# Attention scores: three-part bf16 products replaced by float32 products on two 64-row tiles, with the token multiplicity as one more row

**Profile.** One profiled execution on the slowest core, in us unless ns is written; L12 is line 12 of the kernel. 1 busy time (PEld: TensorE's weight loads), 2 busy tenths in 40 slices (PEclk: granted clock), 3 DMA queues, 4 the chain that ended last, 5 costly groups with the idle time before them and its releaser, 6 DMA issues.

```text
span 1209.0 us, 18605 instructions
## 1 busy us (share of the span) xinstructions
PE 925.8 (77%) x5720; PEld 534.2 (44%) x5720; DVE 858.5 (71%) x2094; ACT 719.5 (60%) x1308; POOL 556.3 (46%) x556
## 2 busy tenths in 40 slices
PE   1455798988779895888779895888779895988763
PEld 1333354544445453544445453544445453544332
DVE  5223887889569974889569974889559974877824
ACT  4143768666557675666557675576557675666510
POOL 2745723573168515673168514674068614250220
PEclk9857999999989998999989998999989998999955
DMA  2105413440143213330143212440143212430000
GB/s 38 33 6 137 99 29 84 95 91 1 45 99 93 53 29 80 89 90 0 44 106 80 58 29 71 97 90 0 44 98 87 59 25 72 96 89 1 14 8 21
DMA packets 73301, 71.92 MB, mean 59 GB/s; under 512 B 44075, under 2 KB 65048, under 8 KB 73240
## 3 DMA queue, kind: packets, MB, share of 16 engines
q1 hardware_dynamic: 68344, 68.23, 23.8%
q0 software_dynamic: 4896, 3.05, 1.7%
HBM read 9.65 MB, written 4.97 MB: 12 GB/s over the span
## 4 chain that ended last, share of the span: by engine, by line
PE 26%; DVE 21%; POOL 20%; issue 19%; SPq 6%; ACT 4%; DMA 2%; DVEq 1%; POOLq 0%; ACTq 0%
DVE negmax L1074 12%; PE slot L1542 9%; POOL rows_flat L552 7%; SPq L397 6%; PE o_acc L1555 5%; PE slot L1439 4%; PE slot L1432 3%; ACT e_flat L858 3%; POOL rows_flat L563 2%; POOL qparts L606 2%; DVE qparts L1143 2%; PE slot L1426 2%; PE slot L1590 2%; DMA ks<-kparts 1%; DVE s_txt L1086 1%
## 5 line engine op out<-in xcount | busy, mean ns | idle before, releaser
L1074 DVE TENSOR_REDUCE negmax<-slot 123x1 f32<-123x861 f32 x448 | 467.2, 1048 | 204.6 <-PE slot L1542 185.9
L858 ACT ACTIVATE e_flat<-slot,negmax 123x861 f32<-123x861 f32 x448 | 437.0, 976 | 289.0 <-DVE negmax L1074 286.2
L1542 PE MATMUL slot<-ks,qs 128*123 128x512 bf16 (+1 forms) x1792 | 415.4, 361 | 141.2 <-ACT e_flat L858 125.2
L1542 PEld LDWEIGHTS slot<-ks,qs 128*123 128x123 bf16 x1792 | 224.1, 139 | 325.2 <-ACT e_flat L858 196.6
L1555 PE MATMUL o_acc<-e_flat,vs 123*32 123x349 f32 (+1 forms) x1792 | 188.8, 538 | 5.5 <-DVE vs L1102 4.8
L552 POOL DMA_INDIRECT rows_flat<-in_L_txt_tables,ids_now x153 | 158.3, 1035 | 62.7 <-issue 62.7
L631 POOL PARTITION_ALL_REDUCE edge<-edge x8 | 3.0, 377 | 225.3 <-issue 225.3
L1555 PEld LDWEIGHTS o_acc<-e_flat,vs 123*32 123x32 f32 x1792 | 47.7, 110 | 109.6 <-issue 97.0
L858 ACT ACTIVATION_READ_ACCUMULATOR e_flat<-slot,negmax 123x1 f32 x448 | 87.1, 194 | 0.0
L715 ACT ACTIVATE kparts<-rest_k 128x861 bf16<-128x861 f32 x32 | 29.4, 920 | 70.9 <-POOL rest_k L366 68.7
L1432 PE MATMUL slot<-nT,wqkv 96*128 96x349 f32 (+1 forms) x128 | 56.5, 568 | 16.4 <-ACT e_flat L858 15.4
(11 more groups left out here) (217 smaller groups left out, 1382.7 us busy)
## 6 DMA issues: line engine op xcount, KB each, us to landing
qs<-qparts SPq DMA_DIRECT2D x256, 107.6 KB
ks<-kparts SPq DMA_DIRECT2D x256, 107.6 KB
patches<-in_x SPq DMA_DIRECT2D x120, 49.0 KB
out<-o_c SPq DMA_DIRECT2D x16, 196.0 KB
rows_flat<-in_L_txt_tables,ids_now POOLq DMA_INDIRECT x153
out<-o_c SPq DMA_DIRECT2D x8, 215.2 KB
e_flat<-in_L_attn_W_qkv SPq DMA_DIRECT2D x1, 192.0 KB
h_all<-text SPq DMA_DIRECT2D x8, 19.2 KB
```

What stands on the lines that cost most here:

```text
L858: j.drain(act.activation(e[:, s % 2, h, :, :], j.tile[0:P, 0:NU].rearrange("p (t q) -> p t q", t=T), ACT.Exp, bias=negmax[:, s % 2, h:h + ...
L1074: dve.tensor_reduce(out=negmax[:, s % 2, h:h + 1], in_=j.tile[0:P, 0:NU], axis=AX.X, op=ALU.max, negate=True).then_inc(negmax_ready, 1)
L1542: ins = pe.matmul(j.tile[0:P, a:z], qs[g][:, h, r, t * P:(t + 1) * P], ks[g][:, h, r, a:z], start=(r == 0), stop=(r == 1))
```

**Timings so far.**

- time, median of 3 runs: 1219.5 us (1217.76 to 1229.57)
- span of the profiled execution: 1209.0 us
- TensorE busy: 925.8 us (77%)
- VectorE busy: 858.5 us (71%)
- ScalarE busy: 719.5 us (60%)
- GpSimd busy: 556.3 us (46%)
- one steady stretch of 141 us (513 to 654): TensorE, VectorE, ScalarE, GpSimd busy: 114.68, 108.30, 91.45, 73.35 us
- subtractions of the parts on VectorE (q, k): 16.8 and 10.2 us
- longest waits by kind: ScalarE for the maximum; VectorE for scores; TensorE for a slot: 286.2, 185.9, 125.2 us in total
- transfers that place the parts: 512, 110 KB each at most

**Computes.**

```python
tokens = layernorm(patches, ln1_g, ln1_b) @ W1 + b1
tokens = layernorm(tokens, ln2_g, ln2_b)
tokens = jnp.concatenate([tokens, tokens, tokens], axis=1)
...
q, k, v = (to_heads(q), to_heads(k), to_heads(v))
scores = jnp.einsum('bhid,bhjd->bhij', q, k) * D ** (-0.5)
attn = jax.nn.softmax(scores, axis=-1)
out = jnp.einsum('bhij,bhid->bhjd', attn, v) * gate
```

**Modification.** q and k are evicted in float32 and copied by transfers onto rows 0 to 31 and 64 to 95 of their tensors (q twice, k once, cut at column 430). Rows 32 and 96 of k hold the logarithm of the multiplicity (log 3 for image tokens, 0 for text), those of q hold ones, the others zeros. A score tile is then two float32 matmuls of 64 rows, on the upper and lower half of TensorE's rows, each into its own bank. The multiplicity is thus in the exponential, whose sum is the denominator; the text sums and the formula for the denominators go, and the feed to the residual is multiplied by 1/3 on image tokens. The comparison masks and the feed-forward inputs get tensors of their own in place of those of the parts. GpSimd fills the spare rows once, in the prologue, after `sum_text(0)` and `patch_scales(1)`.

```diff
-            def place(g, side, h, r):
...
-            def place_quad(g, turn):
...
+            def spread_quad(body, c, g):
+                Job(body, f"q{g}", c).wait_drained(sp)
                 for h in range(HQ):
-                    for side, r in ((0, 2), (0, 3), (1, 0), (1, 1)):
-                        place(g, side, h, r)
+                    for r in range(2):
+                        load(q2[g][HALF * r:HALF * r + DH, h, :], qn[DH * h:DH * h + DH, :], spread[g])
+                Job(body, f"k{g}", c).wait_drained(sp)
+                for h in range(HQ):
+                    load(k2[g][0:DH, h, 0:KA], kn[DH * h:DH * h + DH, 0:KA], spread[g])
+                    load(k2[g][HALF:HALF + DH, h, :], kn[DH * h:DH * h + DH, KA:NU], spread[g])
...
+            def spare_rows():
+                step(pool.memset(log_copies[:, :], LOG3))
+                step(pool.memset(log_copies[:, :].rearrange("p (t q) -> p t q", t=T)[:, :, PI:P], 0.0))
+                for g in range(2):
+                    for a in (DH, HALF + DH):
+                        step(pool.memset(q2[g][a:a + DH, :, :], 0.0))
+                        step(pool.memset(k2[g][a:a + DH, :, :], 0.0))
+                        step(pool.memset(q2[g][a:a + 1, :, :], 1.0))
+                    step(pool.tensor_copy(k2[g][DH:DH + 1, :, 0:KA],
+                                          log_copies[DH:DH + 1, 0:KA].unsqueeze(1).to_broadcast([1, HQ, KA])))
+                    step(pool.tensor_copy(k2[g][HALF + DH:HALF + DH + 1, :, :],
+                                          log_copies[HALF + DH:HALF + DH + 1, KA:NU].unsqueeze(1).to_broadcast([1, HQ, KB])))
+                pool.sem_inc(spare_rows_ready)
...
-            def low_part(parts, k, mid_ready, parts_ready, turn):
...
                 patch_scales(1)
+                spare_rows()
                 finish_norm("u", 0, u, P, u_ready)
                 finish_norm("n", 0, n2, P, n_ready)
-                low_parts(0)
...
-                j.drain(copy(rest[k][:, :], j.tile[:, 0:NU]))
-
-            def top_part(body, b, k, g):
...
-            def mid_part(k, turn):
...
+                j.drain(copy({"q": qn, "k": kn}[k][:, :], j.tile[:, 0:NU]))
...
-            def text_sums(body, b, s, heads):
...
-            def denominators(s):
...
-                chain(dve.reciprocal(rden[:, s % 2, :], den[:, s % 2, :]))
+                chain(dve.reciprocal(rden[:, s % 2, :], s_all[:, s % 2, :]))
...
             def scores(body, b, s, h):
                 g, t = s // T, s % T
                 if t == 0:
-                    pe.wait_ge(placed[h], PLACED * (2 * b + g + 1))
+                    pe.wait_ge(spread[g], SPREAD * (b + 1))
                 j = job(body, f"s{s}.{h}", b)
-                for r in range(2):
-                    for a, z in pieces(NU):
-                        ins = pe.matmul(j.tile[0:P, a:z], qs[g][:, h, r, t * P:(t + 1) * P], ks[g][:, h, r, a:z],
-                                        start=(r == 0), stop=(r == 1))
-                j.fill(ins)
+                cols = slice(t * P, (t + 1) * P)
+                pe.matmul(j.tile[0:P, FIRST:BANK], q2[g][0:HALF, h, cols], k2[g][0:HALF, h, 0:KA],
+                          start=True, stop=True)
+                j.fill(pe.matmul(j.tile[0:P, BANK:BANK + KB], q2[g][HALF:128, h, cols], k2[g][HALF:128, h, :],
+                                 start=True, stop=True))
```

More of the change, by code:

```diff
@@ L52 @@
 STEPS = 2 * T
-PARTS = [((0, 0), (0, 2)), ((0, 1), (1, 2)), ((1, 0), (2, 0)), ((1, 1), (2, 1))]
+KA = 430
+KB = NU - KA
+FIRST = BANK - KA
+LOG3 = float(np.log(3.0))
 NEXT_JOBS = {(2, 0): ["A4"], (3, 1): ["A5"], (4, 3): ["A6"], (6, 0): ["A7"], (8, 0): ["A8"], (8, 2): ["A9"],
@@ L187, in build @@
         nT = sb("nT", [KP, NU])
[L189 to L193, removed]
+        qn = sb("qn", [128, NU])
+        kn = sb("kn", [128, NU])
+        q2 = [sb(f"q2_{g}", [128, HQ, NU]) for g in range(2)]
+        k2 = [sb(f"k2_{g}", [128, HQ, KB]) for g in range(2)]
+        log_copies = sb("log_copies", [128, NU])
+        share = sb("share", [128, 1])
         v = [sb(f"v{g}", [P, T, HQ * DH]) for g in range(2)]
@@ L221, in build @@
         w_tok = sb("w_tok", [P, T])
-        less = [(qparts, kparts)[t // 3][0:P, t % 3, :] for t in range(T - 1)] + [sb("less_last", [P, NU], BF16)[:, :]]
+        less = [sb(f"less{t}", [P, NU], BF16)[:, :] for t in range(T)]
         above_cnt = sb("above_cnt", [P, T])
@@ L234, in build @@
         take = sb("take", [P, 3, T])
-        hz = [rest[k] for k in "qk"]
+        hz = [sb(f"hz{g}", [128, NU]) for g in range(2)]
         hT = [pn_flat[:, 0:NU], rows_flat[:, 0:NU]]
@@ L266, in build @@
         hub_ready = sem("hub_ready")
[L267 to L275, removed]
+        spread = [sem(f"quad{g}_spread") for g in range(2)]
+        spare_rows_ready = sem("spare_rows_ready")
         negmax_ready = sem("negmax_ready")
@@ L300, in wait @@
                 eng.wait_ge(s, value)
[L302 to L307, removed]
+        SPREAD = 16 * 4 * HQ
+        HALF = 64
         def settle(eng):
@@ L359, in restart @@
                     self.n = 0
[L361 to L366, removed]
         def run(eng, iteration, prologue, epilogue):
@@ L487, in prologue @@
                         place_text(0)
-                        place_quad(0, 0)
+                        spread_quad("prologue", 0, 0)
             def iteration(body, b, nxt, prev):
-                place_quad(1, 2 * b + 1)
+                spread_quad(body, b, 1)
                 if nxt:
                     place_text(b + 1)
-                    place_quad(0, 2 * b + 2)
+                    spread_quad(body, b, 0)
                     sp.wait_ge(patches_normed, b + 3)
@@ L525, in _ @@
             step(pool.memset(images[:, :], 1.0))
-            step(pool.memset(v_weight[:, :], 1.5))
+            step(pool.memset(v_weight[:, :], 3.0))
+            step(pool.memset(share[:, :], 1.0 / 3.0))
             step(pool.memset(copies[:, :], 3.0))
@@ L815, in evict_embedded, with evict_query_key @@
                 act.sem_inc(embedded[name[1]])
-            def evict_query_key(body, b, k, g, turn):
+            def evict_query_key(body, b, k, g):
                 j = Job(body, f"{k}{g}", b)
                 j.wait_filled(act)
-                wait_placed(act, turn)
-                if g == 0:
-                    wait(act, gelu_ready, 2 * b)
-                j.drain(copy(rest[k][:, :], j.tile[:, 0:NU]))
-            def top_part(body, b, k, g):
-                Job(body, f"{k}{g}", b).wait_drained(act)
-                parts, ready = {"q": (qparts, q_top_ready), "k": (kparts, k_top_ready)}[k]
-                copy(parts[:, 0, :], rest[k][:, :]).then_inc(ready, 1)
-            def mid_part(k, turn):
[L836 to L839, removed]
+                j.drain(copy({"q": qn, "k": kn}[k][:, :], j.tile[:, 0:NU]))
             def evict_values(body, b, g):
@@ L857, in exp_scores, with gelu_z @@
                 act.wait_ge(negmax_ready, (b * STEPS + s) * HQ + h + 1)
-                j.drain(act.activation(e[:, s % 2, h, :, :], j.tile[0:P, 0:NU].rearrange("p (t q) -> p t q", t=T),
+                j.drain(act.activation(e[:, s % 2, h, :, :], j.tile[0:P, FIRST:FIRST + NU].rearrange("p (t q) -> p t q", t=T),
                                        ACT.Exp, bias=negmax[:, s % 2, h:h + 1], accum_out=s_all[:, s % 2, h:h + 1]))
-            def gelu_z(body, c, g, turn):
+            def gelu_z(body, c, g, b):
                 j = Job(body, f"C{3 + g}", c)
                 j.wait_filled(act)
-                act.wait_ge((q_parts_ready, k_parts_ready)[g], turn)
+                wait(act, gelu_ready, 2 * b)
                 j.drain(copy(hz[g][:, :], j.tile[:, 0:NU]))
@@ L903, in prologue @@
                 evict("prologue", "A9", 0, nT[0:D, :], D, P)
[L904 to L909, removed]
+                evict_query_key("prologue", 0, "q", 0)
+                evict_query_key("prologue", 0, "k", 0)
                 evict_values("prologue", 0, 0)
@@ L924, in iteration @@
                             if at == (4, 2):
-                                gelu_z(body, b, 0, 2 * b + 2)
+                                gelu_z(body, b, 0, b - 1)
                             if at == (5, 2):
-                                gelu_z(body, b, 1, 2 * b + 2)
+                                gelu_z(body, b, 1, b - 1)
                             if at == (7, 3):
@@ L934, in iteration @@
                         if at == (0, 2):
-                            evict_query_key(body, b, "q", 1, 2 * b + 1)
-                        if at == (0, 3):
-                            top_part(body, b, "q", 1)
+                            evict_query_key(body, b, "q", 1)
                         if at == (1, 0):
[L939 to L944, removed]
+                            evict_query_key(body, b, "k", 1)
                         if at == (6, 2):
@@ L993, in epilogue @@
                 evict_route(body, b, b)
```

(63 more changed lines are left out.)

39 lines of the change are left out of this document (5 added, 34 removed).

**Estimate beforehand.** TensorE (82% busy) and VectorE (77%) were taken to limit in turns, plus one long stop. 1219.5 - 66 - 40 + 26 = 1139.5, said as 1140 us, 8 times in 10 between 1100 and 1190.

**Effect.** The kernel now needs 6.2% less time.

The kernel after takes 1146.8 us (median of 4 runs, 1139.86 to 1154.14), the kernel before 1224.45 us in the 4 runs beside it: a ratio of 0.938, 95% interval 0.931 to 0.945. Runs of one kernel lie up to 2% apart here (before: 1209.12 to 1232.47 us in 13 runs), and the profiled execution of before was a short one, that of after one near its median; so their spans differ by only 1209.0 - 1147.4 = 61.6 us, where the medians differ by 77.7.

A forecast was written before the change was run, and what follows sets the result against it.

The forecast's parts named there:

- the stop: Steady batches: without parts, ScalarE and TensorE no longer wait on GpSimd's late remainder of k; 11 us in each of 6, -66 us.
- the relief of VectorE and ScalarE: Steady batches: text sums, denominators, subtractions and roundings go; a third to a half counted as time, 5 us a batch, -40 us.
- TensorE unchanged: Score tiles: two overlapping float32 row tiles take 0.85 to 0.95 us against 0.93 for four bf16 matmuls; no gain, no loss.
- the slower outcome that was feared: Score tiles: row tiles run one after the other, 1.69 us instead of 0.93; 340 us more, about 1480 us; slower 0.11.
- The prologue: Ahead of u's normalisation: GpSimd's filling costs about 37 us, the shorter way to first scores returns about 11; +26 us.
- the shorter way to the first scores: Prologue: the path from k to the first scores gets shorter and gives back about 11 us.

**Why the prediction was right, and what in it was off.**

1140 us was forecast and 1146.8 measured: 79.5 us less was expected, 77.7 found between the medians. The main causes were named rightly, but two terms were mis-sized and made up for each other: the stop was priced too high (66 us, where its end alone gave 28.6 us of the traced stretch) and the relief of VectorE and ScalarE too low (40, where it gave 62 once the stop was gone). The closeness of the sum is in part luck. Between the two profiled executions the difference is only 61.6 us: the attention stretch, from the first to the last score maximum on VectorE, fell by 90.8 us (1035.8 to 945.0) and what follows it by 2.5, where the forecast had 106 for stop and relief together, and the part ahead of it grew by 31.7, where it had 26. Read against the traces, of which that of the kernel before is a short execution, the forecast is 18 us too favourable.

**The main cause** is that TensorE's idle time in the attention stretch fell from 182 to 62 us. Two things did that, the end of a stop and less work on the other engines. In each steady batch of the kernel before ScalarE stood 11.4 us for GpSimd's subtraction of k; GpSimd was late through an all-reduce and what follows it; and as all engines pass their jobs in one order, TensorE stood 10.7 us too. With the stop alone put back into the kernel after, and none of the old work on VectorE or TensorE, the stretch is 1017.8 us; with the stop alone taken from the kernel before it is 1007.2. So from 1035.8 us the end of the stop alone gives 28.6 us, the relief alone 18.0, and both together 90.8: about 44 us come only with both. In whole times, the stop put back alone took the kernel from 1146.8 to 1216.83 us, and the old work put back alone, without the stop, to 1213.45 us; the kernel before takes 1220.29 and 1217.74 us beside them. Both of these kernels also pay the 32 us of the new prologue, which the kernel before does not have. With that price either one is enough to lose the whole gain.

**The end of the stop, forecast at -66 us (11 us in each of 6 steady batches).** What failed is the reading of a stop as a price that can be added. Taken from the kernel before by a move of one operation on GpSimd, it gave 38 us of the time and 28.6 of the stretch. Put back into the kernel after, it cost 70 us of the time and 72.8 of the stretch. In the kernel before the stop's end took 53 us from TensorE's idle time, but the busy time of TensorE and of VectorE rose by 24 us each for the same instructions (878 and 824 in 1007 us): on VectorE the scaling of v alone grew from 47.3 to 62.6 us. In the kernel after, TensorE stands idle for only 62 us of the stretch, so nearly all of its standing counts (56 us more idle time), and a lower granted clock comes on top (17 us more busy time).

**Relief of VectorE and ScalarE, forecast at -40 us.** The forecast listed about 23 us a batch of work taken off (13 of text sums and denominators, 3 of subtractions, 7 of ScalarE's roundings) and counted "a third to a half" of it, but wrote 5 us a batch. A third to a half of 23 is 8 to 12 us; 5 is a third of VectorE's 16 alone. The whole relief with the stop already gone was 62 us of the stretch (1007.2 to 945.0), more than the 40, and 63 when all the work was put back into the kernel after (1008.4). Where the stop stands, all of it was worth 18 us (1035.8 to 1017.8). Put back alone, the text sums and denominators cost 27 us of the time (1174.22 against 1146.8) and 19 of the stretch, for 105 us of work on VectorE. ScalarE's roundings, which the forecast counted in, were worth nothing: with all 64 back the kernel took 1146.95 us. The 43 us of the stretch that neither of the two explains when put back alone may lie with the subtractions on VectorE, with GpSimd's work that holds VectorE up, with the waits of VectorE at the loop's end and the clock (told in the last section), or come only when these meet; they were not taken apart.

**TensorE unchanged, forecast at 0.** A score tile was put at 0.85 to 0.95 us, against 0.93 before; it takes 422.9 / 448 = 0.94. This held in time: with the old work on all the other engines and no stop, the stretch is 1008.4 us with two float32 row tiles and 1007.2 with four bf16 matmuls. The two tiles do run side by side, and back to back every pass takes 0.36 us, 0.72 a score tile (kernel after, around 567 us):

```profile
567.01 0.52 PE L1457 MATMUL slot<-k,q 64*123 64x430 f32 x1
567.01 0.52 PE L1459 MATMUL slot<-k,q 64*123 64x431 f32 x1
567.37 0.52 PE L1457 MATMUL slot<-k,q 64*123 64x430 f32 x1
567.38 0.52 PE L1459 MATMUL slot<-k,q 64*123 64x431 f32 x1
567.73 0.52 PE L1457 MATMUL slot<-k,q 64*123 64x430 f32 x1
567.74 0.52 PE L1459 MATMUL slot<-k,q 64*123 64x431 f32 x1
```

In the slower outcome that was feared the second tile starts when the first ends; here both start within 0.01 us. The Trainium skill, "TensorE: Matmul & The Clock Gate", Part 3 on packing small matmuls, says that matmuls on different row groups run concurrently with a few ns between their starts; the trace agrees. What the forecast did not see is that TensorE's busy time grows by 3% (906 against 878 us), which may cost something now that TensorE is busy 94% of the stretch; no run here shows how much.

**The prologue, forecast at +26 us.** GpSimd's filling of the spare rows was forecast at 37 us and took 38.2, ahead of u's norm. Two misses cancel in the 37: a memset costs less an element than was read from a small one (2.96 us for 3444 elements, 0.48 for 448), and the four copies of the logarithms, 1.6 us each, were left out. The first maximum came 31.7 us later, which leaves 6.5 us for the shorter way to the first scores, not 11. With the rows filled at other places of the prologue the first maximum came 26.0 us earlier, and the kernel took 1127.88 us. The stretch was 6.1 us longer there: GpSimd's filling for the second quad delayed its next work into the first batch, where TensorE waited 5.8 us for a norm of GpSimd, against 0.2 in the kernel after.

**What to carry to other kernels.**

Before pricing an engine's busy time, look in the timeline for the moment in a loop at which every engine stands, and ask which one engine they all wait for; here such a stop, made by one operation placed too early on GpSimd, cost as much (70 us, put back alone) as all the work on VectorE, ScalarE and GpSimd that the change removes (67 us, put back without it). Prices of waits do not add: take each one away from the old kernel and also put it back into the new one, for the two numbers can lie far apart (38 and 70 us for this stop). And a one-time filling is not free because it is done once: 38 us stood in the path of a 1147 us kernel because the filling was placed before the norm that everything waits for.

**What the runs showed of the hardware that was not expected.**

**The granted clock falls after a stop.** The kernel before around one stop. Columns: window and length in us, busy us (and instructions) of TensorE, its weight loads, VectorE, ScalarE, GpSimd; then the granted clock, the DMA share and GB/s.

```profile
585.00:597.00 12.00, 10.28 (x71) 5.76 (x73) 8.65 (x17) 10.20 (x21) 0.38 (x1) 1.00 0.38 85
597.00:608.00 11.00, 0.79 (x12) 0.13 (x4) 0.51 (x2) 1.44 (x2) 6.12 (x5) 0.76 0.00 0
608.00:613.00 5.00, 4.51 (x16) 3.37 (x17) 1.47 (x4) 3.84 (x10) 4.18 (x4) 0.51 0.61 140
613.00:623.40 10.40, 9.40 (x71) 6.36 (x70) 8.98 (x27) 5.81 (x12) 8.38 (x10) 1.00 0.66 168
```

TensorE was all but idle from 597 to 608 us and then worked for 5 us at 0.51 of full speed, so at the 1.2 GHz level for nearly all of it, before it was back at 2.4 GHz. A stop thus costs more than its length: the four matmuls of a score tile took 1.70 us right behind the stop and 0.90 to 0.95 between 706 and 710 us.

**VectorE stood at the end of a loop body, and nothing in the profile released it.** In three kernels, the one before, the one before with GpSimd's edge search later, and the one after with all the old work back, VectorE was idle once a steady batch for 3 to 4 us behind the last text sum of an iteration. This row of the waits is of the kernel before, over the whole span (us in total, times, longest):

```profile
DVE negmax L1074 <- issue: 16.4, 5, 3.5
```

In the two others such waits are 18.5 us (5 times) and 17.9 us (8 times, 5 of them of 3 to 4 us at that place). In the kernel after there is one, of 2.4 us, at another place, and in the remaining kernels there are none to three, 5.6 us in all at most. The profile's DMA queue for instructions (q14) shows 44 packets in the kernel before, 45 and 43 in the two others of the three, and 17 or fewer in the rest. That VectorE stood because its program was being fetched, and that this is a matter of the program's length, is an inference; the kernel with only the text sums back has 17 packets and no such wait.

**GpSimd after the all-reduce.** 6.85 to 7.7 us passed between the end of the all-reduce and the next operation in the steady batches of the kernel before, and 5.8 to 6.2 us ahead of it in the two kernels where GpSimd had work right before. No instruction is shown in them. The Trainium skill, "GPSIMD Engine Reference", section 2.1 on instruction dispatch, says that the first call of a freshly loaded kernel pays a load of about 6 us that no instruction in the profile shows; the gaps agree roughly in size. That they are such a load is an inference. With the all-reduce placed behind the work on k, and these gaps with it, ScalarE's wait for k was gone.

**Memsets on GpSimd hold VectorE up.** In the kernel with half of the spare rows filled while VectorE computes the token numbers, a float32 operation of 8x77 elements with a constant took 3.06 us in place of 0.18 beside a memset of 2.96 us, while the int32 ones with two tensors kept their 0.23 us. The Trainium skill, "SBUF — State Buffer", section "SBUF: two separate sides", says that VectorE in a mode that uses both ports and GpSimd lock a shared pair of ports for a whole instruction, and the later one stands; the rows agree, if the float32 operation with a constant runs in such a mode. In the steady batches the scaling of v (two tensors in SBUF) was also longer than its median of 292 ns: between 240 and 900 us it took 441 ns in the mean before, 393 after with less work on GpSimd, and 612 in the kernel before with the edge search later, so the place of GpSimd's work counts as well as its amount. For that pair the same section names the lock too: VectorE with two inputs in SBUF against a GpSimd operation that reads SBUF. What it costs the kernel was not measured.
